# Self attention on one core: one mask product of 384 columns per head, both row tiles' scores in one PSUM bank

### What is the reference?

```python
q = _rope(q, cos, sin)
k = _rope(k, cos, sin)
qg = q.reshape(B, KVH, G, S, HD)                       # B=8, KVH=4, G=4, S=256, HD=128
scores = jnp.einsum('bkgqd,bksd->bkgqs', qg, k) * scale
causal = jnp.triu(jnp.full((S, S), -jnp.inf, dtype=x.dtype), k=1)
scores = scores + causal
attn = jax.nn.softmax(scores, axis=-1)
out = jnp.einsum('bkgqs,bksd->bkgqd', attn, v)
...
x = x + out @ Wo
```

### Which lines change?

Both row tiles of a head now lie in one bank, tile 0 in columns 0 to 127 and tile 1 in columns 128 to 383. One bf16 product of the identity with [triangle, zeros, triangle], 384 columns wide, opens the bank; the two score products accumulate onto it. The constant grows from 128 to 384 columns, and the row maxima and exponentials read the new places.

```diff
-    k.causb = k.sb("causb", [P, P], BF16)
+    k.causb = k.sb("causb", [P, P + S], BF16)
...
+        def seen(t):
+            return NK if cross else (t + 1) * P
+
+        def scores(h, r, t):
+            if cross:
+                return k.ps[h][:, (r % 2) * TB + t, 0:NK]
+            return k.ps[h][:, (r % 2) * TB, t * P:t * P + seen(t)]
...
+                    if not cross:
+                        nc.tensor.matmul(k.ps[h][:, (r % 2) * TB, 0:P + S], k.identb[:, :], k.causb[:, :], start=True, stop=False)
                     for t in range(TB):
-                        nk = NK if cross else (t + 1) * P
-                        o = k.ps[h][:, (r % 2) * TB + t, :]
-                        last = nc.tensor.matmul(o[:, 0:nk], qT[h][:, r, t * P:(t + 1) * P],
-                                                kT[h][:, 0:nk], start=True, stop=cross)
-                        if not cross:
-
-                            last = nc.tensor.matmul(o[:, t * P:nk], k.identb[:, :],
-                                                    k.causb[:, :], start=False, stop=True)
+                        last = nc.tensor.matmul(scores(h, r, t), qT[h][:, r, t * P:(t + 1) * P],
+                                                kT[h][:, 0:seen(t)], start=cross, stop=cross or t == TB - 1)
                     last.then_inc(s.scored[h], 1)
...
-    c["c_causb"] = np.triu(np.full((P, P), NEG), 1).astype(bf)
+    above = np.triu(np.full((P, P), NEG), 1)
+    c["c_causb"] = np.concatenate([above, np.zeros((P, P)), above], 1).astype(bf)
```

More of the change, by code:

```diff
@@ L588, in row_max @@
                         for t in range(TB):
-                            last = nc.vector.tensor_reduce(mx[h][:, b + t:b + t + 1], k.ps[h][:, b + t, 0:(t + 1) * P], AX_X, ALU.max)
+                            last = nc.vector.tensor_reduce(mx[h][:, b + t:b + t + 1], scores(h, r, t), AX_X, ALU.max)
                         link(h, u, f"max{r}", last)
@@ L678, in exps @@
                         sc = esc[h][:, t, r:r + 1] if cross else scale
-                        last = nc.scalar.activation(probs[h][:, m, 0:nk], k.ps[h][:, m, 0:nk], ACT.Exp,
+                        last = nc.scalar.activation(probs[h][:, m, 0:nk], scores(h, r, t), ACT.Exp,
                                                     bias=nb[h][:, m:m + 1], scale=sc, accum_out=den[h][:, m:m + 1])
```

### What does the profiler show before the change?

One profiled execution on the slowest core, in us unless ns is written; L12 is line 12 of the kernel. 1 busy time (PEld: TensorE's weight loads), 2 busy tenths in 40 slices (PEclk: granted clock), 3 DMA queues, 4 the chain that ended last, 5 costly groups with the idle time before them and its releaser, 6 DMA issues. The chain is left out here.

```text
span 4137.1 us, 57933 instructions
## 1 busy us (share of the span) xinstructions
PE 3579.5 (87%) x17616; PEld 2756.4 (67%) x17616; DVE 2639.7 (64%) x7558; ACT 1644.6 (40%) x4218; POOL 1412.7 (34%) x2085
## 2 busy tenths in 40 slices
PE   7999997589678999999999999998499999999565
PEld 5676765445366888888888888886356556556454
DVE  5666565532247888888888888873666666666531
ACT  3444442133234455555554545441243443443221
POOL 0000000068615555555555555552111111111055
PEclk9999998589868999999999999999699999999665
DMA  2000002335500111111111111110100000000346
GB/s 75 0 0 0 0 0 68 116 65 85 117 14 19 40 28 40 29 36 30 35 37 27 37 27 39 28 21 12 57 1 0 0 0 0 0 0 0 115 111 144
DMA packets 220951, 149.99 MB, mean 36 GB/s; under 512 B 117104, under 2 KB 208656, under 8 KB 220208
## 3 DMA queue, kind: packets, MB, share of 16 engines
q1 hardware_dynamic: 193664, 111.49, 10.5%
q0 software_dynamic: 22848, 31.69, 4.6%
q10 hardware_dynamic: 4224, 4.19, 0.3%
HBM read 105.64 MB, written 41.61 MB: 36 GB/s over the span
## 5 line engine op out<-in xcount | busy, mean ns | idle before, releaser
L1921 DVE SCALAR_TENSOR_TENSOR dl_y<-ps,dl_taps,dl_y 128x255 f32<-128x255 f32 (+2 forms) x1536 | 652.4, 474 | 129.5 <-ACT dl_y L1817 125.3
L1652 PE MATMUL ps<-xnT,dl_wkqv 128*128 128x256 f32 x2048 | 546.2, 393 | 27.5 <-DVE dl_lp L1964 21.8
L1652 PEld LDWEIGHTS ps<-xnT,dl_wkqv 128*128 128x128 f32 x2048 | 370.7, 194 | 78.3 <-issue 34.9
L379 POOL TENSOR_TENSOR at_rs<-at_ss,mhalf 128x15 f32<-128x15 f32 x32 | 125.5, 3922 | 745.1 <-DVE at_ss L566 745.1
L1575 POOL TENSOR_TENSOR dl_rn<-dl_n,mhalf 128x4 f32<-128x4 f32 x128 | 173.4, 1354 | 548.0 <-DVE dl_n L1937 548.0
L465 PE MATMUL ps<-at_shared,at_v 128*128 128x256 f32 (+2 forms) x1280 | 315.7, 380 | 4.6
L1817 ACT ACTIVATE dl_y<-ps,dl_taps 128x256 f32<-128x256 f32 x512 | 260.2, 560 | 106.1 <-PE ps L1652 106.0
L405 PE MATMUL ps<-at_wq,at_xb 128*128 (+1 forms) x512 | 247.6, 618 | 36.0 <-POOL at_xb L373 33.9
L441 PE MATMUL ps<-at_kT,at_qT 128*128 128x320 f32 (+2 forms) x1024 | 271.2, 397 | 2.8 <-ACT at_kT L671 2.8
L1593 POOL TENSOR_TENSOR dl_inv_u<-dl_inv_u,dl_inv_tmp 64x30 f32<-64x30 f32 (+14 forms) x480 | 260.1, 542 | 37.6
L465 PEld LDWEIGHTS ps<-at_shared,at_v 128*128 128x128 f32 (+1 forms) x1280 | 211.1, 190 | 89.3 <-issue 64.0
(11 more groups left out here) (348 smaller groups left out, 7798.5 us busy)
## 6 DMA issues: line engine op xcount, KB each, us to landing
dl_grow<-decay_rows SPq DMA_DIRECT2D x128, 128.0 KB, 3.0
sp_wgu<-in_w1gu SPq DMA_DIRECT2D x12, 768.0 KB, 5.3
dl_wkqv<-in_w1kqv SPq DMA_DIRECT2D x16, 512.0 KB, 4.6
delta_diag<-dl_lp SPq DMA_DIRECT2D x512, 8.0 KB
dl_diag<-delta_diag_tt SPq DMA_DIRECT2D x512, 8.0 KB, 1.7
moe_wgu<-in_w0gu SPq DMA_DIRECT2D x16, 448.0 KB, 10.6
sp_wd<-in_w1d SPq DMA_DIRECT2D x12, 384.0 KB, 6.2
dl_wo<-in_w1o SPq DMA_DIRECT2D x16, 256.0 KB, 3.6
```

The lines of the kernel that those rows point to most:

```text
L1652: last = nc.tensor.matmul(bank(h, m // 2, (m % 2) * S, (m % 2 + 1) * S), wkqv[h][:, c, m * P:(m + 1) * P], k.xnT[:, c, u.seq * S:(u.seq + ...
L1921: last = nc.vector.scalar_tensor_tensor(y[h][:, m, back:S], bank(h, m // 2, (m % 2) * S, (m % 2 + 1) * S - back), taps[h][:, m, KC - 1 - b ...
```

### How fast was the old version?

| what | us |
|---|---|
| three runs: median (lowest to highest) | 4150.28 (4146.95 to 4150.4) |
| the profiled execution's own time | 4138.86 |
| its span | 4137.1 |
| TensorE busy, matmuls, over the span | 3579.5 (87%) |
| TensorE busy in the 200 us from 300 to 500, inside self attention | 184.31 |
| VectorE busy there | 123.68 |
| ScalarE busy there | 80.21 |
| granted TensorE clock there | 1.00 |

### What happened to the run time?

New time over old: 0.9972, so close to no change.

The kernel took 4135.65 us (median of six runs, 4131.25 to 4139.39) against 4149.56 (4144.17 to 4151.7, six runs of the kernel before): the medians lie 13.9 us or 0.34% apart. The ratio that the runs of both give, which is not the quotient of the two medians, is 0.9972, with a 95% interval of 0.9960 to 0.9983: 0.28% faster. The forecast was 4146.5 us, between 4139 and 4154.

A forecast was written before the change was run, and what follows sets the result against it. The prediction took TensorE to bound about half of a self-attention stage and VectorE the other half. It counted 32 stages x 0.12 = 3.8 us saved on heads 0 and 1, nothing on heads 2 and 3: 4146.5 us, between 4139 and 4154.

The forecast's parts named there:

- The gap behind a short mask: Scores of heads 0 and 1: float32 weight load unhidden by a 128-column mask, about 0.055 us behind each of four masks.
- a price for each change of type (the way to 4157 us): Score products: gap comes from each type switch, zero columns outweigh the saving, 7 us more; slower by over 0.2%: 0.06.
- Heads 0 and 1 bring 0.12 us a stage, 3.8 us in all: Self-attention, TensorE-bound half: the pair of scores falls from 1.75 to 1.63 us, 0.12 us in each of 32 stages.
- On heads 2 and 3 the same gain goes into the wait for VectorE, so I count nothing: Self-attention, second half: VectorE sets the pace, so the same gain on TensorE becomes wait and counts nothing.
- The starting value and the range: Whole kernel: sum begun at 4150.28 us, forecast 4146.5, between 4139 and 4154; within 0.2% given 0.85.

### Why the prediction missed the time, and which of its steps failed

The change takes away time in which TensorE stood before a float32 product: about 0.055 us behind each mask product of 128 columns, the main cause, and 0.07 us once a stage at the first score product of head 2. A self-attention stage falls from 19.767 to 19.575 us, and 32 such stages give about 6.2 us. The first comparison measured 13.9 us between the medians (ratio 0.9972, interval 0.9960 to 0.9983); the same kernel measured again, against new runs of the kernel before, gave a ratio of 0.9995 (0.9985 to 1.0004), and a kernel with two banks but both masks first, whose stage is as short, gave 0.9983 (0.9974 to 0.9992). The 6.2 us, a ratio of 0.9985, lies between these, though just outside the interval of the first comparison; the kernel before by itself moved by 9.4 us from the first group of runs to the last. The other 7.7 us of the first comparison were not found in any work that the change touches.

- **The gap behind a short mask: right.** The prediction read about 0.055 us behind each of four masks as a float32 weight load that a mask of 128 columns doesn't hide. With masks of 256 columns in the same places, and as many changes of type as before, the product of 128 columns took 0.23 us and the one of 256 columns 0.44, against 0.28 and 0.49 behind the short masks. That also fells its rival, a price for each change of type (the way to 4157 us). The runs show that the gap needs a short mask and a float32 product behind it; that the weight load fills it is the reading that fits, with float32 loads recorded at 0.19 us and bf16 loads at 0.10, and was not measured apart. The Trainium skill, TensorE: Matmul & The Clock Gate, section LDWEIGHTS (loading the stationary operand), puts a load at its columns divided by 1.2, in nanoseconds, which is 107 ns for 128 columns. By that page the estimate of the gap would be 107 less the 55 ns of a short mask, some 52 ns; the trace agrees, with 55. Only the float32 load fits this figure: a mask of 128 columns and a bf16 mask of 256 behind it took 0.17 us together, 0.16 by their columns.
- **One bank and one product: no part of the gain.** With two banks and two mask products a head, both ahead of the score products, the stage took 19.577 us; with one bank but short masks behind each product, 19.767.
- **Heads 0 and 1 bring 0.12 us a stage, 3.8 us in all: right.** With the new masks on these heads alone a stage took 0.117 us less.
- **"On heads 2 and 3 the same gain goes into the wait for VectorE, so I count nothing": this step failed.** With the new masks on heads 2 and 3 alone a stage took 0.083 us less, 2.7 us in 32 stages. VectorE does set the pace there, but it waited for TensorE once itself: the rotation of the keys, which stands on VectorE between the normalisations of heads 2 and 3, needs the key projection, and that follows the scores of heads 2 and 3 on TensorE. With its last gap the pair of scores takes 1.63 us instead of 1.82, 0.19 less and not the same 0.12 as on heads 0 and 1, as the first score product there had taken 0.07 us more. The rotation starts 0.07 us sooner behind the normalisation of head 2, and head 3 is normalised 0.07 us sooner. Only the rest became new wait on TensorE. Masks of 256 columns between the products save 0.07 us on this pair and bring the stage the same 0.07, so that saving alone is enough to end VectorE's wait.
- **The starting value and the range failed by the spread of the runs.** The sum began at 4150.28 us, the median of three runs that lay within 3.5 us, and went 7.5 us to either side without a run that shows it. The kernel before had medians of 4149.56, 4142.62 and 4140.17 us in three groups, and in the later groups runs of one kernel lay 7 to 21 us apart: the kernel before 4134.69 to 4148.92 in 33 runs, the change 4125.87 to 4144.61 in twelve. With both terms the sum from 4150.28 would have been 4144, inside the range, and 4135.65 is some 8 us below it; from 4142.62 or 4140.17 the same 6.2 us lead to 4136.4 or 4134.0. Why the first group of the kernel before was slower stays open.
- **Where some of that spread lies.** From the first to the last projection of delta attention, eight traces with the same code there took 1575.8 to 1582.3 us. The clock early in that stage doesn't order them: a mean of 0.89 over its first 200 us goes with 1582.3 us in the kernel with two banks and both masks first, and with 1576.1 in the one with one bank and short masks. In the last stage of self attention the trace of the kernel before has a granted clock of 0.50 from 662 to 664 us, where the trace after stayed at 1.00 through that stage, and one group of eight mix products took 2.77 us instead of 1.54. The trace with two banks and both masks first shows the same 2.77, with the new order, so it doesn't belong to the old masks.

What stays open is the size on the whole kernel. The stage times repeat within 0.006 us (19.571 to 19.577 in three traces of the new order), but two groups of runs put the change at 13.9 and 1.4 us, and no run separates the 6.2 us from what else moves the time. Whether the shorter stage makes a later fall of the clock likelier or less likely wasn't tried.

### What carries over to other kernels?

Price a short bf16 product among float32 ones by what it leaves unhidden, not by its columns alone: here a mask of 128 columns with a float32 product behind it cost as much TensorE time, 0.11 us, as one of 256. Where another engine paces a stretch, look along that engine's own order for the one step that still waits for the engine you shorten; a gain there gets through to it. And before laying a range of a few microseconds, ask how far runs of the same kernel lie apart, in more than one group of them: a stage read from the trace, times the number of stages, is then the better measure.

### What was not expected of the hardware?

- For the scores of two heads the order of the products mattered more than their columns: 1.75 us before with the last gap, 1.64 after, though the new order streams 128 mask columns more per head.
- TensorE's busy time fell, from 184.31 to 182.99 us of the 200 us from 300 on, while stages became shorter. The gap behind a short mask counts as busy in the records. The Trainium skill, Perfetto Trace Analysis, section Identifying the Most-Contended Engine, warns that matmul busy time is a poor measure of TensorE's distance from its limit; this trace agrees.
- Two executions of the same delta attention lay 6.5 us apart, as much as the whole change is worth, and a lower granted clock early in that stage did not go with the longer one: 0.87 over the first 200 us with 1576.9 us, 0.89 with 1582.3.
- A product of 128 columns was not slow by itself: a bf16 mask of 128 columns with a bf16 mask behind it added no more than its columns (0.17 us for both masks), and 0.055 us more with a float32 product behind it.
